# All four pair chunks of layer 1 as float32r passes, with two a banks and a product bank

## The diff under test

All four chunks are split: ScalarE writes a high part and VectorE a low part of each, and TensorE takes three float32r passes per chunk with split weights. A product bank `z_bank` takes the products of chunks 0 to 2; chunk 3's products go over x in `x_bank`. The bank for it comes from the a groups, which have two instead of three. The squares of four tiles are made and split at once (step 15 of every fourth tile), in layer 1's bank, and DMAs copy each tile's rows into the stacked operand; before, two squares and one subtraction were made in every tile. In most tiles ScalarE writes the relu of layer 2's sum into x's bank, and VectorE adds from there. Layer 1's steps are placed anew.

```diff
-BANKS = 3
+A_BANKS, D_BANKS = 2, 3
...
-SPLIT = (0, 3)
-PLAIN = (1, 2)
-Z0_AT, HI0_AT, LO0_AT = 13, 15, 15
-Z_AT, HI3_AT, LO3_AT, SQUARE_AT, STACK_AT = (0, 2, 3), 5, 5, (7, 8), 8
-L1_AT = {6: 0, 7: 1, 8: 2, 9: 3, 10: 4}
-P_AT, P_LO_AT, SUM1_AT, BASE_AT, SUM2_AT = 11, 11, 12, 13, 9
-FOLD1_AT, FOLD2_AT = (6, 7), (10, 14)
-TURN_TILE, TURN_AT = TPB - 3, (2, 11)
-KEEP_AT = (1, 2, 4, 10)
+Z0_AT, HI0_AT, LO0_AT = 14, 0, 0
+Z_AT, HI_AT, LO_AT = (1, 4, 7), (3, 6, 9), (3, 6, 9)
+L1_AT = {2: (0,), 5: (1,), 8: (2,), 11: (3, 4)}
+L1_AT_LATE = {3: (0,), 5: (1,), 8: (2,), 11: (3, 4)}
+P_AT, P_LO_AT, SUM1_AT, BASE_AT, SUM2_AT = 12, 12, 13, 13, 11
+FOUR = 4
+SQUARES_TILE, SQUARES_AT = FOUR - 2, 15
+FOLD1_AT, FOLD2_AT = (2, 5), (12, 15)
+TURN_TILE, TURN_AT, TURN_OUT_AT = TPB - 3, (0, 11), (1, 12)
+KEEP_AT = (2, 5, 8, 10)
...
-        w0 = sb("w0", [P, len(PLAIN), N])
-        w0h = sb("w0h", [P, len(SPLIT), N], F32R)
-        w0l = sb("w0l", [P, len(SPLIT), N], F32R)
+        w0h = sb("w0h", [P, CHUNKS, N], F32R)
+        w0l = sb("w0l", [P, CHUNKS, N], F32R)
...
+        x_four = sb("x_four", [FOUR * F, C])
+        sq_hi = sb("sq_hi", [FOUR * F, C], F32R)
+        sq_lo = sb("sq_lo", [FOUR * F, C], F32R)
+        z_hi = sb("z_hi", [P, CHUNKS, C], F32R)
+        z_lo = sb("z_lo", [P, CHUNKS, C], F32R)
         z_stack = sb("z_stack", [3 * F, 2, C], F32R)
...
+        def product_place(t, k):
+
+            if t == 0:
+                return spread_bank[0][k]
+            if t == 1:
+                return xb[:, 1, k + 1, :]
+            return x_bank[:, :] if k == CHUNKS - 1 else z_bank[:, :]
 
...
+            def stack(t):
+
+                par, rows = t % 2, slice(F * (t % FOUR), F * (t % FOUR + 1))
+                sp.wait_ge(four_split, t // FOUR + 1)
+                wait(sp, l1_done, t - 1)
+                for q, part in enumerate((sq_hi, sq_lo, sq_hi)):
+                    sp.dma_start(z_stack[F * q:F * (q + 1), par, :].bitcast(F32),
+                                 part[rows, :].bitcast(F32)).then_inc(stacked[par], 16)
...
-                place = spread_bank[k] if t == 0 else l1_bank[:, :] if k == 0 else x_bank[:, :]
-                nc.scalar.activation(z_hi[:, SPLIT.index(k), :], place, ACT.Copy).then_inc(z_hi_ready, 1)
...
-            def square(t, step):
-
-                par = t % 2
+                nc.scalar.activation(z_hi[:, k, :], product_place(t, k), ACT.Copy).then_inc(z_hi_ready, 1)
+
+            def square_four(n, t):
+
+                act.wait_ge(four_in, 16 * (n + 1))
+                act.wait_ge(sum1_added, t + 1 if t == 0 else t + 2)
+                nc.scalar.activation(l1_bank[:, :], x_four[:, :], ACT.Square).then_inc(four_squared, 1)
+                if n > 0:
+                    act.wait_ge(stacked[0], 48 * (FOUR * n // 2 - 1))
+                    act.wait_ge(stacked[1], 48 * (FOUR * n // 2))
+                nc.scalar.activation(sq_hi[:, :], x_four[:, :], ACT.Square).then_inc(four_squared, 1)
...
+            def relu_layer2(t):
+
+                act.wait_ge(pool_summed, pool_steps(t, POOL_OPS))
+                act.wait_ge(z_lo_ready, CHUNKS * min(t + 3, T))
+                nc.scalar.activation(x_bank[:, :], a_part[:, t % 2, :, :].rearrange(flat), ACT.Relu).then_inc(relued, 1)
...
+                    if turns_in(t) and at == TURN_OUT_AT[0]:
+                        turn_out(t // TPB + 1, 0, l1_bank[:, :])
+                    if turns_in(t) and at == TURN_OUT_AT[1]:
+                        turn_out(t // TPB + 1, 1, x_bank[:, :])
...
                     if t + 1 < T:
-                        if at == HI3_AT:
-                            high_part(t + 1, 3)
-                        if at in SQUARE_AT:
-                            square(t + 1, SQUARE_AT.index(at))
+                        if at == HI0_AT and t > 0:
+                            high_part(t + 1, 0)
+                        if at in HI_AT:
+                            high_part(t + 1, HI_AT.index(at) + 1)
                         if at == P_AT:
                             layer1_out(t + 1)
-                    if t + 2 < T:
-                        if at == BASE_AT:
-                            base(t + 2)
-                        if at == HI0_AT:
-                            high_part(t + 2, 0)
+                    if at == SUM2_AT and t > 0 and not turns_in(t):
+                        relu_layer2(t - 1)
+                    if t + 2 < T and at == BASE_AT:
+                        base(t + 2)
+                    if squares_in(t) is not None and at == (1 if t == 0 else SQUARES_AT):
+                        square_four(squares_in(t), t)
...
-                if k in PLAIN:
-                    wait(dve, l1_done, t)
-                    to = z[:, PLAIN.index(k), :]
-                elif t == 0:
-                    to = spread_bank[k]
-                elif k == 0:
-                    dve.wait_ge(sum1_added, t)
-                    to = l1_bank[:, :]
-                else:
-                    dve.wait_ge(z_ready, CHUNKS * t + k)
-                    to = x_bank[:, :]
-                nc.vector.tensor_tensor(to, one, other, ALU.mult).then_inc(z_ready, 1)
...
             def low_product(t, k):
 
-                dve.wait_ge(z_hi_ready, len(SPLIT) * t + SPLIT.index(k) + 1)
-                place = spread_bank[k] if t == 0 else l1_bank[:, :] if k == 0 else x_bank[:, :]
-                nc.vector.tensor_tensor(z_lo[:, SPLIT.index(k), :], place, z_hi[:, SPLIT.index(k), :].bitcast(F32),
+                dve.wait_ge(z_hi_ready, CHUNKS * t + k + 1)
+                nc.vector.tensor_tensor(z_lo[:, k, :], product_place(t, k), z_hi[:, k, :].bitcast(F32),
                                         ALU.subtract).then_inc(z_lo_ready, 1)
...
+            def low_four(n):
+
+                dve.wait_ge(four_squared, 2 * (n + 1))
+                nc.vector.tensor_tensor(sq_lo[:, :], l1_bank[:, :], sq_hi[:, :].bitcast(F32),
+                                        ALU.subtract).then_inc(four_split, 1)
...
             def sum_layer2(t):
 
-                dve.wait_ge(pool_summed, pool_steps(t, POOL_OPS))
-                new = a_part[:, t % 2, :, :].rearrange(flat)
+                if t + 1 < T and not turns_in(t + 1):
+                    dve.wait_ge(relued, t + 1 - turned_tiles(t + 1))
+                    new = x_bank[:, :]
+                else:
+                    dve.wait_ge(pool_summed, pool_steps(t, POOL_OPS))
+                    new = a_part[:, t % 2, :, :].rearrange(flat)
...
                             scalar=e_ring[:, t % (2 * TPB), field:field + 1], in1=scaled[:, slot, cols],
                             op0=ALU.mult, op1=ALU.add)
                     last.then_inc(d_added, 1)
 
-                    if t == 0 and at == 0:
-                        low_product(1, 0)
                     if t + 1 < T:
+                        if at == LO0_AT:
+                            low_product(t + 1, 0)
                         if at in Z_AT and t > 0:
                             products(t + 1, Z_AT.index(at) + 1)
-                        if at == LO3_AT:
-                            low_product(t + 1, 3)
-                        if at == STACK_AT:
-                            stack_low(t + 1)
+                        if at in LO_AT:
+                            low_product(t + 1, LO_AT.index(at) + 1)
                         if at == P_LO_AT:
                             low_part(t + 1)
                         if at == SUM1_AT:
                             sum_layer1(t + 1)
-                    if t + 2 < T:
-                        if at == Z0_AT:
-                            products(t + 2, 0)
-                        if at == LO0_AT:
-                            low_product(t + 2, 0)
+                    if t + 2 < T and at == Z0_AT:
+                        products(t + 2, 0)
+                    if squares_in(t) is not None and at == (2 if t == 0 else SQUARES_AT):
+                        low_four(squares_in(t))
...
-            def layer1(t, k, first):
-
-                if first:
-                    pe.wait_ge(turned_out, turned_before(t))
+            def layer1(t, k):
+
+                if k == 0:
                     wait(pe, sum1_added, t)
-                if k in PLAIN:
-                    pe.wait_ge(z_ready, CHUNKS * t + k + 1)
-                    i = PLAIN.index(k)
-                    nc.tensor.matmul(l1_bank[:, :], w0[:, i, :], z[:, i, :], start=first, stop=False)
-                elif k in SPLIT:
-                    i = SPLIT.index(k)
-                    pe.wait_ge(z_lo_ready, len(SPLIT) * t + i + 1)
-                    nc.tensor.matmul(l1_bank[:, :], w0h[:, i, :], z_hi[:, i, :], start=first, stop=False)
-                    nc.tensor.matmul(l1_bank[:, :], w0l[:, i, :], z_hi[:, i, :], start=False, stop=False)
-                    nc.tensor.matmul(l1_bank[:, :], w0h[:, i, :], z_lo[:, i, :], start=False, stop=False)
+                    if t == 0:
+                        pe.wait_ge(turned_out, 2)
```

(213 more changed lines are left out.)

4 lines of the change are left out of this document (removed).

## The computation

```python
B, F, D, LAYER_SIZE = 1024, 32, 32, [128, 128]
e = jnp.stack([tbl_f[ids[:, f]] for f in range(32)], axis=1)      # (1024, 32, 32)
x0 = prev = e
outs = []
for W in (filter_0, filter_1):                                    # (1024, 128) and (4096, 128)
    z = jnp.einsum('bhd,bmd->bhmd', x0, prev)
    b, h, m, d = z.shape
    cur = jax.nn.relu(jnp.einsum('bpd,pn->bnd', z.reshape(b, h * m, d), W))
    prev = cur
    outs.append(cur)
z = jnp.sum(jnp.concatenate(outs, axis=1), axis=-1)               # (1024, 256)
h = jnp.concatenate([z, dense_ctx], axis=1)
h = jnp.maximum(h @ W_top1 + b_top1, 0.0)
h = jnp.maximum(h @ W_top2 + b_top2, 0.0)
y = h @ W_top3
```

## Where the time went without the edit

| what | value |
|---|---|
| median of 3 runs | 1721.65 us (1721.17 to 1722.61) |
| the profiled execution's own time, and its span | 1721.8 us, 1719.8 us |
| granted TensorE clock | 1.00 |
| busy share of TensorE, VectorE, ScalarE, GpSimd | 97%, 90%, 81%, 87% |
| VectorE's busy time | 1546.0 us |
| chain that ended last, TensorE's share | 95% |
| VectorE's update of layer 2's sum (L626), 56 of them | 1169 ns each |

### Its profile

One profiled execution on the slowest core, in us unless ns is written; L12 is line 12 of the kernel. 1 busy time (PEld: TensorE's weight loads), 2 busy tenths in 40 slices (PEclk: granted clock), 3 DMA queues, 4 the chain that ended last, 5 costly groups with the idle time before them and its releaser, 6 DMA issues.

```text
span 1719.8 us, 28321 instructions
## 1 busy us (share of the span) xinstructions
PE 1660.5 (97%) x7072; PEld 1317.1 (77%) x7072; DVE 1546.0 (90%) x4814; ACT 1394.2 (81%) x4571; POOL 1502.4 (87%) x1158
## 2 busy tenths in 40 slices
PE   0899999999999999999999999999999999999998
PEld 0678777877877877777777787787787778778775
DVE  1799899999999999999999999999999999999894
ACT  1688888888888888888888888888888888888894
POOL 7899999999999999999989999999999997787782
DMA  3311121112211221121221122121212112111100
GB/s 75 73 49 65 53 68 61 61 48 66 72 47 51 65 71 48 63 60 39 82 65 44 55 59 73 50 65 57 61 64 59 48 55 80 46 48 62 58 1 0
DMA packets 66943, 97.51 MB, mean 57 GB/s; under 512 B 8601, under 2 KB 25529, under 8 KB 66778
## 3 DMA queue, kind: packets, MB, share of 16 engines
q1 hardware_dynamic: 58586, 91.49, 15.5%
q0 software_dynamic: 8192, 4.21, 2.9%
HBM read 89.38 MB, written 6.30 MB: 56 GB/s over the span
## 4 chain that ended last, share of the span: by engine, by line
PE 95%; POOL 2%; ACT 1%; DVE 1%; issue 1%; DMA 0%; DVEq 0%; ACTq 0%
PE d_bank L791 14%; PE a_bank L791 13%; PE a_bank L792 13%; PE a_bank L793 13%; PE d_bank L793 13%; PE d_bank L792 13%; PE l_bank L773 6%; POOL landing L314 2%; PE l_bank L777 2%; PE l_bank L778 2%; PE l_bank L779 2%; PE l_bank L782 1%; PE a_bank L883 1%; ACT scaled L410 1%; PE a_bank L872 0%
## 5 line engine op out<-in xcount | busy, mean ns | idle before, releaser
L410 ACT ACTIVATE scaled<-a_bank,e_ring 128x128 f32<-128x128 f32 x4096 | 1165.6, 378 | 244.1 <-PE a_bank L793 236.3
L654 DVE SCALAR_TENSOR_TENSOR mixed<-d_bank,e_ring,scaled 128x128 f32<-128x128 f32 x4096 | 1123.5, 339 | 107.8 <-ACT scaled L410 105.1
L318 POOL TENSOR_TENSOR pair<-mixed 128x512 f32<-128x512 f32 x512 | 660.4, 1305 | 115.6 <-DVE mixed L654 100.8
L791 PE MATMUL a_bank<-w1h,p_hi 128*128 128x512 f32 x1024 | 452.2, 442 | 0.0
L791 PE MATMUL d_bank<-w1h,p_hi 128*128 128x512 f32 x1024 | 400.8, 391 | 4.1 <-DVE mixed L654 4.1
L792 PE MATMUL a_bank<-w1l,p_hi 128*128 128x512 f32 x1024 | 399.8, 390 | 0.0
L793 PE MATMUL a_bank<-w1h,p_lo 128*128 128x512 f32 x1024 | 399.7, 390 | 0.0
L793 PE MATMUL d_bank<-w1h,p_lo 128*128 128x512 f32 x1024 | 399.2, 390 | 0.0
L792 PE MATMUL d_bank<-w1l,p_hi 128*128 128x512 f32 x1024 | 398.8, 390 | 0.0
L318 POOL TENSOR_TENSOR a_sum<-pair 128x512 f32<-128x512 f32 x256 | 342.4, 1337 | 20.1
L314 POOL DMA_INDIRECT landing<-in_tbl,ids_all x256 | 261.1, 1020 | 47.1 <-issue 15.9
(11 more groups left out here) (126 smaller groups left out, 1078.3 us busy)
## 6 DMA issues: line engine op xcount, KB each, us to landing
xb<-x_rows SPq DMA_DIRECT2D x310, 256.0 KB
landing<-in_tbl,ids_all POOLq DMA_INDIRECT x256, 3.9
x_rows<-x_t SPq DMA_DIRECT2D x32, 128.0 KB
x_rows<-x_t SPq DMA_DIRECT2D x32, 64.0 KB
landing<-in_wt SPq DMA_DIRECT2D x1, 512.0 KB, 6.4
e_ring<-in_wt SPq DMA_DIRECT2D x1, 512.0 KB, 10.5
mixed<-in_w_pairs SPq DMA_DIRECT2D x1, 256.0 KB, 3.2
mixed<-in_w_swapped SPq DMA_DIRECT2D x1, 256.0 KB, 3.0
```

Source lines behind the costliest of these rows:

```text
L318: nc.gpsimd.tensor_tensor(out_, in0, in1, ALU.add).then_inc(pool_summed, 1)
L410: last = nc.scalar.activation(scaled[:, at % (2 * HALF), h * N:(h + 1) * N], a_bank[bank_no(t, at)][:, h, :], ACT.Copy, scale=e_ring[:, t ...
L654: last = nc.vector.scalar_tensor_tensor(out=mixed[:, slot, cols], in0=d_bank[bank_no(t, at)][:, h, :], scalar=e_ring[:, t % (2 * TPB), fie ...
L791: nc.tensor.matmul(o, p_hi[:, par, cols], hi, start=True, stop=False)
```

## A guess before measuring

The prediction took TensorE to bound the kernel in every tile. A 22 us saving less 8 us after the squares and 2 us at the start gave 12 us: 1709 us, range 1697 to 1726 us.

## Measured

Run time went up by 4.0%.

The changed kernel takes 1790.92 us (median of 4 runs, 1788.93 to 1792.7) against 1721.86 us for the kernel before: ratio 1.0397, 95% interval 1.0385 to 1.0409. It is slower by 69 us, outside the predicted range.

What follows compares the result with a forecast made beforehand.

Steps and rivals of the forecast that it cites:

- The saving: TensorE, two newly converted chunks: three 0.23 us passes instead of 0.86 us each, 0.34 us a tile, about 22 us over 64 tiles.
- the engines that feed it keep up: ScalarE's net 0.9 us a tile fits its 3.7 us waits; VectorE's net 0.3 us leaves it just behind TensorE.
- The mis-sized term: After every fourth tile, two squares and a subtraction right before chunk 0's split cost about 0.5 us, 16 times: 8 us.
- 2 us at the start: The start-up splits four chunks instead of two, costing 2 us.
- The rival: Two a banks, ScalarE's steps 11 to 13: TensorE held 0.5 us a tile, 32 us, about 1731 us; slower overall: chance 0.22.

## Afterwards

### Why the prediction was wrong

**Main cause.** The change shortened TensorE's own work, but TensorE was made to ask for layer 1's operands before they were there, and it stood still for longer than it saved. Distances between the starts of successive matmuls above 0.228 us sum to about 64 us at the matmuls of layer 1's chunks and 16 us at the stacked operand, and the other matmuls lost some 10 us more than before, against some 21 us saved. With the chunks taken one step later and the copies into the stacked operand issued ahead of the loads, and nothing else changed, the kernel takes 1732.38 us instead of 1790.92; with the fold of layer 1's sums in two other steps as well, 1714.25 us against 1722.66 for the kernel before on the same chip. All of the changed arithmetic is still in that last kernel, and its distances at the chunks sum to 4.5 us.

**The saving was about right.** The forecast was 0.34 us a tile for two chunks as three passes of 0.23 us instead of 0.86 us. Where TensorE doesn't wait, a plain tile takes 24.73 us instead of 25.15: 0.42 us.

**The step that failed: "the engines that feed it keep up".** This was judged from sums over a tile: ScalarE with 3.7 us of waits to spare, VectorE with 1.6 us. Those sums hold. VectorE is busy 89% of the changed kernel's span and 92% of the faster kernel's with later chunks, copies first and the moved fold, which does the same work. What counts is when chunk 0 is split: its product is made in step 14, high and low parts in step 0 of the next tile, and TensorE wants it at the end of step 2. Through steps 11 to 14 VectorE has something extra behind every block and ScalarE three extras, so both come to step 0 late. In a plain tile VectorE finished the low part at 595.18 us and TensorE's matmul, idle 0.26 us before it, began at 595.33; with the chunks taken one step later the operand of the same tile was there 1.07 us early.

**The mis-sized term.** The prediction gave back 8 us, 0.5 us after every fourth tile's squares, and 2 us at the start. The tiles after the squares did lose 0.6 us beside the other tiles (25.9 to 25.3), and the start took 1.4 us more and the first tile 2.3 us more. But every other tile lost at chunk 0 too: plain tiles would be 24.73 us and are 25.30, which eats the saving of 0.42 us and 0.15 more. Two terms were left out altogether:

- The fold of layer 1's sums, two additions of VectorE once per block, moved by the change to steps 2 and 5. They took 0.47 and 0.33 us before (medians) and take 2.12 and 1.11 us after; the tile with the fold went from 25.71 to 29.01 us. The timeline of tile 17 (start us, length us) shows the first addition end right behind GpSimd's longest one:

```profile
516.24 0.47 PE L832 MATMUL l_bank<-z_hi,w0h 128*128 128x512 f32 x1 [0.96 <-DVE z_lo L628]
...
518.28 2.41 POOL L366 TENSOR_TENSOR a_sum<-a_sum 128x1024 f32<-128x1024 f32 x1
518.68 2.30 DVE L664 TENSOR_TENSOR fold<-sum 128x256 f32<-128x256 f32 x1
...
521.94 0.68 DVE L628 TENSOR_TENSOR z_lo<-z_bank,z_hi 128x512 fp32r<-128x512 f32 x1
...
522.67 0.50 PE L832 MATMUL l_bank<-z_hi,w0h 128*128 128x512 f32 x1 [1.39 <-DVE z_lo L628]
```

  GpSimd's addition ends at 520.69 us, the fold at 520.98; the low part of chunk 1 behind it is late and TensorE idles 1.39 us. The 0.96 us at chunk 0 were lost before the fold began. The products and low parts around it, which read PSUM, keep their 0.68 us. The Trainium skill, page "SBUF — State Buffer", section "SBUF: two separate sides", says that VectorE and GpSimd share a port pair as an exclusive lock, which a VectorE operation with two SBUF inputs needs too against a GpSimd operation that reads SBUF, and that the loser blocks until the other's instruction is done. The trace agrees: the fold has both inputs in SBUF, took 2.30 us here, and in each of the seven blocks where a GpSimd addition is under way its first addition ends 0.3 us behind that one; in the last block, where none is, it takes 0.41 us. In steps 12 and 15, where it meets the end of a shorter GpSimd addition or none, the two take a median of 0.71 and 0.28 us.

- The copies into the stacked operand. In one tile of each block they are issued behind the loads that wait for the next block's rows, and TensorE waited for them 7 times, up to 3.6 us. With the copies issued first, and no other edit, the kernel took 1773.29 us and that tile 26.27 us instead of 28.17.

**The rival was wrong too.** The one way to be slower that was named was the smaller number of a banks with ScalarE's added work, at 0.5 us a tile and about 1731 us (a sum that leaves out the 8 and 2 us above). The kernel before with its a groups on two banks takes 1724.13 us, ratio 1.0005 (0.9995 to 1.0015), and in the changed kernel TensorE's weight loads wait 7.0 us in all for ScalarE's reads. The last kernel has both, two a banks and ScalarE's added work, waits 11.2 us there and is faster than the kernel before.

**What stays open.** The start and end of the last and fastest kernel are still longer than before: its first tile takes 29.9 us against 25.2, its last but one 27.8 against 25.1. Those tiles weren't tried by themselves. How the 64 us at the chunks divide between the late hand-over and the fold is known only by tiles: 25 us of them lie in the tiles with the fold, 9 of these at chunk 0, which comes before it. With the fold moved to steps 8 and 10 alone the kernel took 1790.38 us, no less, as half of what its tiles gained was lost in the tiles behind them and the rest in the tiles that wait for the copies, with more stretches below full clock there.

### What to carry to other kernels

A budget of busy time per tile doesn't say whether an operand is there when it is asked for: follow each hand-over (product, high part, low part, matmul) step by step, and give it at least one step of slack, as one step was worth 0.57 us in every plain tile here. When a change moves small operations to new steps, look up what each meets there: a VectorE addition of two SBUF operands against GpSimd's additions, or a small copy behind large loads in one DMA queue. Single repairs can look useless while another wait takes over the slack; here two that returned 24 and 18 us alone returned 58 together.

### What the runs showed of the hardware beyond what was expected

TensorE's clock fell to half behind a long wait. With only the chunks taken later, TensorE stood 4.13 us before the stacked operand in tile 6, and the granted clock of the stretch behind it is 0.79 on average (stretch, its length, busy TensorE, granted clock, DMA share, GB/s):

```profile
core 0: us, PE busy (x), PEclk, DMA share, GB/s
217.00:230.00 13.00, 13.00 (x58) 1.00 0.29 86
230.00:236.00 6.00, 3.56 (x16) 1.00 0.29 106
236.00:244.00 8.00, 6.31 (x21) 0.79 0.28 104
244.00:252.00 8.00, 8.00 (x35) 1.00 0.31 101
```

At half speed, 1.2 of 2.4 GHz, matmuls start 0.43 us apart. In the changed kernel tiles 6 and 54 show this and take 31.7 and 31.4 us beside 28.0 to 29.0 us for the others of their place. That run's mean clock is 0.997, the one with later chunks alone 0.992: there every such tile shows it, which is where part of the returned time went (place 6, 28.17 to 29.87 us). With the copies first the mean is 0.999.
